# Gated cross-attention layer on one core: a quarter of the values projected between queries and scores at the entry, and a keys' split moved by a turn

## The edit

In the entry, the first quarter of pair 0's values, V0, is computed between the queries of the first head and its scores, and V1 between the queries of the second head and its scores; V2 and V3 stay at the end. ACT and DVE take the halves of V0 and V1 at the places that follow from it. POOL no longer divides all probabilities of head 1 before it takes the low halves of head 0's transposed probabilities, but alternates halves. And the low halves of the second head's keys, which POOL took at the end of a turn (and of the entry) for the next turn, are taken within that next turn, behind the low halves of the first head's attention and ahead of the second head's bias and mask.

```diff
--- before.py
+++ after.py
@@ -110,8 +110,8 @@
     def quarters(kind, s):
         return [(kind, s, j) for j in range(B // 2)]
 
-    ENTRY = [("Q", 0, 0), ("Q", 0, 1)] + quarters("S", 0) + [("Q", 1, 0), ("Q", 1, 1)] + quarters("S", 1) + [
-        ("V", j) for j in range(B // 2)]
+    ENTRY = [("Q", 0, 0), ("Q", 0, 1), ("V", 0)] + quarters("S", 0) + [
+        ("Q", 1, 0), ("Q", 1, 1), ("V", 1)] + quarters("S", 1) + [("V", 2), ("V", 3)]
 
     PROJECTIONS = ([("Q", 0, 0), ("Q", 0, 1)] + quarters("A", 0) + quarters("S", 0)
                    + [("Q", 1, 0), ("Q", 1, 1)] + quarters("A", 1)
@@ -729,12 +729,12 @@
             keys_lo_of(0, 1)
             weight_lo(entry_units, ("TQ", 0, 1))
             add_bias_and_mask(0, 32, entry.done(("S", 1, 3)))
-            normalize_probs(1)
+            normalize_probs(1, [0])
             transposed_probs_lo(0, 0)
+            normalize_probs(1, [1])
             transposed_probs_lo(0, 1)
             weight_lo(entry_units, ("TV", 0, 1))
             weight_lo(entry_units, ("TV", 1, 1))
-            keys_lo_of(1, 1)
 
             with pool.Fori(0, LOOPS) as i:
                 weight_lo(body_units, ("TO", 0, 0), i)
@@ -744,6 +744,7 @@
                 transposed_probs_lo(2 * i + 1, 1)
                 for j in range(B // 2):
                     attention_lo(("A", 0, j), 2 * i)
+                keys_lo_of(1, i + 1)
                 add_bias_and_mask(1, 16 * i + 32, body.done(("S", 0, 3), i))
                 normalize_probs(2 * i + 2)
                 for j in range(B // 2):
@@ -756,7 +757,6 @@
                 normalize_probs(2 * i + 3)
                 weight_lo(body_units, ("TV", 0, 2), i)
                 weight_lo(body_units, ("TV", 1, 2), i)
-                keys_lo_of(1, i + 2)
 
             weight_lo(epi_units, ("TO", 0, 0))
             weight_lo(epi_units, ("TO", 1, 0))
@@ -765,6 +765,7 @@
             transposed_probs_lo(H - 3, 1)
             for j in range(B // 2):
                 attention_lo(("A", 0, j), H - 4)
+            keys_lo_of(1, PAIRS - 1)
             add_bias_and_mask(1, 16 * PAIRS, epi.done(("S", 0, 3)))
             normalize_probs(H - 2)
             for j in range(B // 2):
@@ -965,6 +966,7 @@
             split_hi(entry, ("Q", 0, 0))
             split_hi(entry, ("Q", 0, 1))
             weight_hi(entry_units, ("TQ", 1, 0), entry.done(("Q", 0, 1)))
+            split_hi(entry, ("V", 0))
             keys_hi(1, 0)
             exps(0, [0])
             split_hi(entry, ("Q", 1, 0))
@@ -972,10 +974,8 @@
             split_hi(entry, ("Q", 1, 1))
             keys_hi(0, 1)
             weight_hi(entry_units, ("TQ", 0, 1), entry.done(("Q", 1, 1)))
-            exps(1, [0])
-            split_hi(entry, ("V", 0))
-            exps(1, [1])
             split_hi(entry, ("V", 1))
+            exps(1)
             transposed_probs_hi(0, 0, None)
             split_hi(entry, ("V", 2))
             transposed_probs_hi(0, 1, None)
@@ -1260,14 +1260,17 @@
             project(entry, ("Q", 0, 1), 0)
             pe.wait_ge(block_ready["C21"], UNITS)
             pe.wait_ge(block_ready["C12"], UNITS)
+            pe.wait_ge(w_ready, entry_units.done(("TV", 1, 0)))
+            values(entry, 0, 0)
             for j in range(B // 2):
                 scores(entry, 0, j, 0)
             pe.wait_ge(w_ready, entry_units.done(("TQ", 1, 0)))
             project(entry, ("Q", 1, 0), 0)
             project(entry, ("Q", 1, 1), 0)
+            values(entry, 1, 0)
             for j in range(B // 2):
                 scores(entry, 1, j, 0)
-            for j in range(B // 2):
+            for j in range(2, B // 2):
                 values(entry, j, 0)
 
 
@@ -1597,6 +1600,7 @@
             split_lo(entry, ("Q", 0, 0))
             transpose_weights(entry_units, ("TQ", 1, 0), 64)
             split_lo(entry, ("Q", 0, 1))
+            split_lo(entry, ("V", 0))
             add_half, maximum = score_steps(entry, 0, 0, 0)
             for half in range(2):
                 add_half(half)
@@ -1608,13 +1612,12 @@
             block_probs(0, 0, True)
             block_probs(0, 1, True)
             transpose_weights(entry_units, ("TQ", 0, 1), 128)
+            split_lo(entry, ("V", 1))
             add_half, maximum = score_steps(entry, 1, 0, 1)
             for half in range(2):
                 add_half(half)
                 maximum(half)
-            split_lo(entry, ("V", 0))
             invert_sums(1, 0)
-            split_lo(entry, ("V", 1))
             invert_sums(1, 1)
             transpose_weights(entry_units, ("TV", 0, 1), 128)
             transpose_weights(entry_units, ("TV", 1, 1), 128)
```

## The program it belongs to

```python
def _L0_xattn_ref(hidden_states, key_value_states, attention_mask, position_bias, ln_weight, w_q, w_k, w_v, w_out):
    x = _rmsnorm(hidden_states, ln_weight)
    h_q = (x @ w_q.T).reshape(b, lq, H, DH)
    h_k = (key_value_states @ w_k.T).reshape(b, lk, H, DH)
    h_v = (key_value_states @ w_v.T).reshape(b, lk, H, DH)
    score = jnp.einsum('bqhd,bkhd->bhqk', h_q, h_k) + position_bias[None]
    score = jnp.where(m, score, -jnp.inf)
    score = jnp.where(m, jax.nn.softmax(score, axis=-1), 0.0)
    attn = jnp.einsum('bhqk,bkhd->bqhd', score, h_v).reshape(b, lq, H * DH)
    return hidden_states + attn @ w_out.T

x = x + jnp.tanh(g_xattn[0]) * _L0_xattn_ref(_layernorm(x), ctx, mask, ...)
x = x + jnp.tanh(g_ffn[0]) * (_layernorm(x) @ (w_ffn * scale).T + ffn_bias)
```

## Where the time went without the edit

| | |
|---|---|
| time, median of 3 runs | 864.76 us (864.19 to 866.89) |
| the profiled execution | 866.15 us, span 864.1 us |
| PE busy | 850.9 us, 98% of the span |
| POOL, DVE, ACT busy | 75%, 72%, 54% |
| chain that ended last | PE 95%; POOL, DVE, SPq, DMA, issue 1% each |
| products of the values, 128x256 (L1117, bank<-wvT,ctxT) | 1536, 186.9 us busy |
| low half of a half of a head's keys (L702, POOL) | 64, 81.7 us busy, 1300 ns each |
| granted PE clock | full in all 40 slices |

### Profiler output for the unedited kernel

How to read it: one execution, slowest core, us unless ns; L and a number is a source line. 1 busy time by engine, 2 the same in 40 slices (tenths; PEclk the granted TensorE clock), 3 DMA queues, 4 the chain that set the end, 5 groups by cost and what they waited for, 6 DMA issues and landing times.

```text
span 864.1 us, 17884 instructions
## 1 busy us (share of the span) xinstructions
PE 850.9 (98%) x4990; PEld 756.0 (87%) x4990; DVE 619.4 (72%) x1309; ACT 467.6 (54%) x1292; POOL 651.9 (75%) x602
## 2 busy tenths in 40 slices
PE   6999999999999999999999999999999999999998
PEld 5888888888989899998989898989898989989986
DVE  4797887767586867676857676675858676767783
ACT  4433443447555656465647474646556564647772
POOL 4787888869787868686877787878778686877690
PEclk9999999999999999999999999999999999999999
DMA  8679888766664746464646565655647474643502
GB/s 233 156 183 218 232 210 214 205 170 125 143 116 123 138 104 127 108 134 97 137 102 132 108 132 105 134 104 121 121 110 129 114 127 107 131 102 86 152 13 86
DMA packets 450157, 116.40 MB, mean 135 GB/s; under 512 B 419920, under 2 KB 424016, under 8 KB 450128
## 3 DMA queue, kind: packets, MB, share of 16 engines
q1 hardware_dynamic: 450128, 116.05, 60.0%
HBM read 78.78 MB, written 37.22 MB: 134 GB/s over the span
## 4 chain that ended last, share of the span: by engine, by line
PE 95%; POOL 1%; DVE 1%; SPq 1%; DMA 1%; issue 1%; ACT 0%; POOLq 0%; DVEq 0%
PE bank L1117 64%; PE bank L1219 17%; PE bank L1145 7%; PE bank L1146 7%; PE bank L1108 1%; DMA ctx_area<-in_ctx 1%; SPq L455 0%; POOL woT L649 0%; POOL pT L661 0%; SPq L473 0%; POOL scores_area L644 0%; ACT scores_area L865 0%; POOL wvT L649 0%; DVE found_max L1408 0%; DVE qT L1380 0%
## 5 line engine op out<-in xcount | busy, mean ns | idle before, releaser
L1117 PE MATMUL bank<-wvT,ctxT 128*128 128x256 f32 x1536 | 186.9, 283 | 0.0
L1117 PEld LDWEIGHTS bank<-wvT,ctxT 128*128 128x128 f32 x1536 | 185.5, 192 | 0.0
L1117 PE MATMUL bank<-xT,wqT 128*128 128x512 f32 x768 | 180.1, 390 | 0.3 <-POOL wqT L649 0.2
L1117 PEld LDWEIGHTS bank<-xT,wqT 128*128 128x128 f32 x768 | 143.1, 188 | 29.8 <-DVE attn_sum L1428 0.4
L1117 PE MATMUL bank<-woT,attnT 128*128 128x512 f32 x720 | 166.5, 390 | 0.0
L1117 PEld LDWEIGHTS bank<-woT,attnT 128*128 128x128 f32 x720 | 134.1, 188 | 27.1
L865 ACT ACTIVATE scores_area<-scores_area,neg_max 128x128 f32<-128x128 f32 x256 | 99.8, 391 | 47.0 <-DVE neg_max L1411 42.8
L1438 DVE STREAM_TRANSPOSE rows<-scores_area 128x512 f32<-128x512 f32 x62 | 41.9, 694 | 83.9 <-POOL scores_area L644 82.6
L702 POOL TENSOR_TENSOR kT<-kept_area,kT 128x512 fp32r<-128x512 f32 x64 | 81.7, 1300 | 23.0 <-ACT kT L913 23.0
L635 POOL TENSOR_TENSOR scores_area<-mask_add,pos 128x1024 f32<-128x1024 bf16 x32 | 69.7, 2177 | 23.8 <-DVE scores_area L1402 23.8
L655 POOL TENSOR_TENSOR attnT<-attn_sum,attnT 128x256 fp32r<-128x256 f32 x120 | 85.3, 747 | 0.0
(11 more groups left out here) (119 smaller groups left out, 1671.1 us busy)
## 6 DMA issues: line engine op xcount, KB each, us to landing
keys<-staged SPq DMA_DIRECT2D x64, 256.0 KB, 2.8
kept_area<-keys SPq DMA_DIRECT2D x32, 512.0 KB, 4.1
blocked_probs<-rows SPq DMA_DIRECT2D x62, 256.0 KB, 2.0
pT_f<-blocked_probs SPq DMA_DIRECT2D x248, 64.0 KB, 2.7
raw<-in_L_xattn_w_k SPq DMA_DIRECT2D x64, 128.0 KB, 3.4
raw<-in_L_xattn_w_q SPq DMA_DIRECT2D x64, 128.0 KB, 3.3
raw<-in_L_xattn_w_v SPq DMA_DIRECT2D x64, 128.0 KB, 3.1
raw<-in_L_xattn_w_out SPq DMA_DIRECT2D x128, 64.0 KB, 2.5
```

Source lines behind the costliest of these rows:

```text
L1117: last = nc.tensor.matmul(bank, stationary[s], moving[t], start=(m == 0), stop=(m == n - 1))
```

## Expected

TensorE, busy for 98% of the span, was taken to bound the kernel. Entry waits -0.9, late softmax +1.0 and first-turn scores +1.4 were summed to about +1.5 us: 866.3 us, range 863.0 to 870.0.

## Measured

About level: a run takes 0.23% more time than it did.

| | before | after |
|---|---|---|
| time, median of 13 runs each | 865.54 us (864.19 to 866.89) | 867.87 us (866.89 to 869.62) |
| ratio | | 1.0023, 95% interval 1.0016 to 1.0031 |
| profiled execution | 866.15 us, span 864.1 us | 867.04 us, span 865.0 us |
| PE busy | 850.9 us | 851.5 us |
| chain that ended last | PE 95% | POOL 40%, PE 29%, issue 26% |

The change costs about 2 us, within 0.3%. In the row of the chain, "issue" is time in which an engine waited for nothing that the profile shows. The spans differ by only 0.9 us because the first stage, which the diff does not touch, happened to end 1.2 us earlier in the execution after: the entry's first queries start at 172.34 us before and at 171.12 us after. From those queries to the end it is 864.1 - 172.34 = 691.8 us before and 865.0 - 171.12 = 693.9 us after, 2.1 us more.

A forecast was written before the change was run, and what follows sets the result against it.

The forecast's parts named there:

- The waits in the entry: Entry, TensorE: two waits of scores on VectorE's low half of the queries should go, about 0.9 us gained.
- The late softmax eats the entry's gain: Entry into first turn: query weights on GpSimd about 1 us later, eating the 0.9 us and costing about 1 us net.
- The alternated halves: GpSimd, ahead of the first turn: alternating halves saves another 1.3 us besides the 2.6 us of keys.
- Why the second head is late: Entry, VectorE: V0's low half delays first head's scores 3 us; V1's, behind ScalarE, puts second head's bias step about 4 us later.
- The sum: Whole kernel: -0.9 + 1.0 + 1.4, about +1.5 us, no change by 0.3%; chance 0.60.
- The moved keys' split: First turn: keys' split before the second head's scores, which may wait up to 1.5 us for late transposed probabilities.
- The slow rival: Later turns: moved split lengthens other engines' chain beyond 41.3 us, 14 turns wait 0.4 us more, about 871 us; slower 0.33.
- my 1 us: Later turns: the moved split lengthens the other engines' 40.1 us chain by about 1 us, just inside TensorE's 41.3 us.

## Review

### Why the prediction was right in kind, and what was mis-sized

The forecast was no change by 0.3%, 866.3 us with a range of 863 to 870: 1.5 us more than the 864.76 us then known. Measured: 867.87 us against 865.54, ratio 1.0023 (1.0016 to 1.0031). The range is wider than any term of the sum, so that the time fell into it says little for the terms; they are taken one by one below. The entry is the start-up part ahead of the loop.

**The main cause.** Two quarters of the values ahead of the scores make the second head's softmax in the entry start late: its bias steps on VectorE begin 21.75 us after the entry's first queries instead of 17.93, 3.8 us later. GpSimd can take the first turn's weights only behind that softmax, and PE's queries of that turn wait for them. Three runs show it. With the values moved, the halves alternated and the keys' split at its old place the kernel took 869.35 us, 0.39% above the kernel before; with the keys' split moved alone, 865.15 us, 0.08% below it (0.9983 to 1.0000). And with nothing moved, but 3.62 us of useless work put ahead of the second head's bias steps on VectorE, it took 869.96 us, 4.25 us more than the kernel before (ratio 1.0029 to 1.0061; 3.3 us in its trace from the entry's first queries on): bias steps 3.5 us late became second queries 3.8 us late, and most or all of that reached the end. In the changed kernel the moved keys and the alternated halves take off the greater part of the lateness; what is left, with 0.4 us of a lower clock, makes those queries 1.14 us late although the entry became shorter by 1.65. The other 1.0 us of the trace's 2.1 is lost behind them, 0.6 up to the third turn and 0.4 at the epilogue.

**The waits in the entry go: right, and worth more than counted.** I took 0.9 us for the two waits between queries and scores, from idle times of 0.47 us each. By PE's starts the entry became 1.65 us shorter. The idle time in a wait's row is less than what the wait costs: between the last product ahead of the first one (at 178.61) and the next at 179.35 lie 0.74 us, where these products otherwise start 0.12 us apart; that is 0.62 us lost, and 0.47 is shown as idle.

**The late softmax eats the entry's gain: right.** The second queries of the first turn start right behind the low half of their weights on GpSimd, 0.1 us before the change (38.39 and 38.52 us from the entry's first queries) and 0.5 us after (39.13 and 39.66). Where PE stands does not matter there. Of the 3.8 us of lateness, the keys moved out of GpSimd's queue take off 2.6 us and the alternated halves a little under 0.9 us; 0.4 us of new waiting for ScalarE comes on, and 0.7 us remain at the weights' low half. I had put this at "about 1 us later".

**The alternated halves: mis-sized.** I counted 1.3 us for them. Both divisions and both low halves of the transposed probabilities still stand ahead of the weights in GpSimd's queue, so what is saved is at most the gap in which GpSimd waited for the second half's sums, 0.85 us in the trace before and none after. This is read from the traces; no run had the halves alternated alone.

**Why the second head is late: half right.** I put down the first head's 3 us to VectorE taking V0's low half first. In the trace the bias steps do follow that low half at once, at 180.87; but the first head's scores themselves start 2.87 us later on PE, at 8.31 instead of 5.44 us after the entry's first queries, because V0's 24 products stand there. The first scores that the bias steps read were through at about 180.1 (the last of their four products starts at 179.79 and takes 0.28), so VectorE's order holds them for at most 0.8 us; PE's order does the rest. For V1 the reason given was right: VectorE waited 1.18 us for its high half and then took 0.61 us for the low half before the second head's bias steps. With V1 put back at the end the kernel took 866.75 us, ratio 1.0007 (0.9998 to 1.0017), so by the ratios taking V1 out again removes 0.16 of the 0.23%; with one quarter ahead of the second head's scores and none ahead of the first's it took 867.07 us, ratio 1.0012 (1.0000 to 1.0023), which removes 0.11, a step that the intervals do not set apart from nothing. Exchanging only the two high halves on ScalarE gave 867.53 us, ratio 1.0018 (1.0009 to 1.0027), which by its time shows nothing for certain.

**The sum: a slip.** I had found that the late softmax "eats the 0.9 us and costs about 1 us net", and then wrote -0.9 + 1.0 + 1.4, which takes the 0.9 us a second time. Without it the sum is +2.4 us, where the medians differ by 2.3 and the profiled executions, from the entry's first queries on, by 2.1. That it comes so close is partly luck: the entry's gain was counted 0.75 us too small, the alternated halves some 0.45 us too large, the moved keys' split 0.4 us too large, and the 0.4 us of a lower clock was not foreseen.

**The moved keys' split: its size was roughly right, its place was not.** I put 1.4 us on the second head's scores of the first turn, out of "up to 1.5" for which no row was given. In the trace they lose 0.4 us there; in all, PE loses 0.6 us from the first turn's second queries to the third turn, and another 0.4 us at the epilogue's start, where the last weights' low half comes late. I had not foreseen the epilogue. In every profiled execution with the moved split, PE waited there for that weight, and in none with the old place.

**The slow rival did not come.** The other engines' turn grew from 40.1 to 40.8 us, less than the 1 us that I expected, and stays below PE's 41.0 us, so no turn between 285 and 700 us waits. The 41.3 us that I had set against it were those of an early turn (242.68 to 283.97 us before) in which the second queries came 0.2 us late; the next turn took 41.0. Against that, 40.1 and my 1 us would have been just outside, not "just inside": the step came out right because the chain grew by 0.7 us only.

What stays open: how the remaining microsecond splits between the keys' split and a single quarter of the values. With one quarter only in the second gap I had expected the moved keys and the alternated halves to cover the 1.9 us of lateness, for a ratio of at most 1.0003; it was 1.0012 (1.0000 to 1.0023). That values ahead of the second head's scores cost something of their own is not ruled out by it, and the intervals are too wide to divide the loss further.

### What to carry to other kernels

Filling an engine's short wait with work taken from later paid nothing here, because what the moved work pushed back was on the way to a later wait. Before such a change, follow the pushed-back result (here a softmax) through the other engines' queues to the next place where the busy engine needs it, and compare its slack with the length of the filler (here 2.9 us of filler for each wait of about 0.8 us). Do not count on the queues in between to take the lateness up: here 3.5 us of it in the start-up part of the pipeline came out as 3.4 us two engines on and as 3.9 us at the third turn. And when several edits stand in one change, run them apart: here the moved keys alone came to a ratio of 0.9992, and the other edits without them to 1.0039.

### What the hardware showed beyond that

PE's granted clock fell to half in the first turn after the change. Stretches of PE after (us; PE busy and its instructions, granted clock, DMA share, GB/s):

```profile
202.00:205.00 3.00, 2.61 (x18) 1.00 0.23 87
205.00:207.00 2.00, 0.56 (x4) 1.00 0.68 180
207.00:210.20 3.20, 2.72 (x12) 0.50 0.61 95
210.20:212.00 1.80, 1.80 (x11) 0.94 0.54 85
```

After waits of 0.39 and 1.92 us with four products between them, the clock stood at half, 1.2 instead of 2.4 GHz, for about 3 us, and the twelve score products of that time started 0.21 us apart instead of 0.12. Most of it was hidden, since the weights' low half came late anyway: the second queries followed it by 0.5 us instead of 0.1, so the clock cost some 0.4 us, an estimate from these two distances. The fall is not the whole of the loss: in three of the thirteen executions the mean granted clock was 1.000 and not 0.998, and they took 866.89, 867.23 and 867.39 us, at the lower end of the thirteen but 1.35 to 1.85 us above the median before. In the profiled executions of the kernel before and of those with V1 back at the end or one quarter in the second gap, PE's waits in this turn were shorter and the clock stayed full; with the 3.62 us of useless work on VectorE it fell after waits of 1.53 and 2.31 us. With the keys' split put back the half clock ran on into the second queries, whose 24 products took 7.5 us instead of 5.6; that is a part of that run's loss. The Trainium skill, "TensorE: Matmul & The Clock Gate", Part 1, says that this clock has two states, and that being throttled is the default which activity releases. The rows above show the two levels, 1.00 and 0.50 (0.94 is the mean of a stretch with both); which of them is the default no run here shows.
